# Five groups of experts instead of eight inside the first attention, taken by chunk; the causal mask added to the scores by VectorE

## The diff under test

It moves three groups (96 items) out of the first attention and into the second part, and takes two products per step off PE.

- Groups are now blocks of four batch rows of one chunk (`ORDER`), so that the tiles of a group lie together. Five groups (160 items) ride in the first attention, one item to every two steps, from step 24 of row 5 on: the product of an item at an even step, its four products at the odd step after it.
- In the first attention PE no longer makes the two mask products. DVE adds the mask to the diagonal of the scores in PSUM, waits for its own write, and takes the maximum.
- The second part has four steps of 16 items ahead of the attention, then 24 items in each of the steps i = 0 to 11: three to every four places k. The products of an item follow its hidden product by two items. So at the start of a step three hidden products and an item's four products stand ahead of the queries. Gates come in steps 0, 1, 3, 4, 5, 7, 8, 9 (before: 0, 2, 4, 6, 8), sums in 0, 2, 3, 4, 6, 7, 8, 10, 11, 12 (before: 1, 3, 5, 7, 9, 11).
- ACT copies the turned keys' rows straight into `kept`, and PE reads them there; the two POOL copies are gone.

```diff
-FIRST_ITEM_ROW, HIDDEN_AT = 3, (0, 2, 3, 5, 7)
-ROW_GROUPS = 8
+ORDER = [(0, 0), (1, 0), (0, 1), (1, 1), (0, 2), (1, 2), (0, 3), (1, 3)] + [(c, r) for c in (2, 3) for r in range(R)]
+EARLY = 5
+EARLY_ITEMS = 4 * E * EARLY
+FIRST_ITEM_STEP = 32 * 5 + 24
...
 def item_at(b, w, s):
-    if b < FIRST_ITEM_ROW or s not in HIDDEN_AT:
-        return None
-    return len(HIDDEN_AT) * (QUADS * (b - FIRST_ITEM_ROW) + w) + HIDDEN_AT.index(s)
+    g = STEPS * (QUADS * b + w) + s - FIRST_ITEM_STEP
+    return g // 2 if g >= 0 and g % 2 == 0 else None
...
             for e in range(2):
-                pe.matmul(s_bank[:, e, 0:width], t.q_stack[64 * e:64 * e + KS, par, u, qt * P:(qt + 1) * P],
-                          t.k_stack[64 * e:64 * e + KS, par, u, 0:width], start=True, stop=False, skip_group_check=True)
-            for e in range(2):
-                mm = pe.matmul(s_bank[:, e, width - P:width], t.ident16[:, :], t.causal16[:, :],
-                               start=False, stop=True, skip_group_check=True)
+                mm = pe.matmul(s_bank[:, e, 0:width], t.q_stack[64 * e:64 * e + KS, par, u, qt * P:(qt + 1) * P],
+                               t.k_stack[64 * e:64 * e + KS, par, u, 0:width], start=True, stop=True)
             mm.then_inc(s_scores, 1)
...
             dve.wait_ge(s_scores, 32 * b + 8 * w + s + 1)
+            diagonal = s_bank[:, :, qt * P:(qt + 1) * P]
+            dve.tensor_tensor(diagonal, diagonal, t.causal[:, :].unsqueeze(1).broadcast_to([P, 2, P]), ALU.add)\
+               .then_inc(s_causal, 1)
+            dve.wait_ge(s_causal, 32 * b + 8 * w + s + 1)
             dve.tensor_reduce(mx[:, w % 2, :, p, qt], s_bank[:, :, 0:(qt + 1) * P], AX.X, ALU.max)\
                .then_inc(s_tile_max, 1)
...
+    def index_at(self, k):
+        if self.items == 16:
+            return k if k < 16 else None
+        if self.items == 24:
+            return 3 * (k // 4) + k % 4 if k < 32 and k % 4 < 3 else None
+        return None
...
     for i in range(GROUPS + 1):
...
+        steps.append(Step(item + 64 + 24 * i, 24 if i < 12 else 0, summed=summed.get(i),
+                          keys=i + 3 if i < GROUPS - 3 else None, gates=gates.get(i),
+                          attend=i if i < GROUPS else None, finish=i - 1 if i > 0 else None))
...
         def pe_queries(pe, i):
-            pe.wait_ge(s_xs, i + 1)
             pe.wait_ge(s_m2_read, before_m2(i) + 1)
...
                 if k == 7 and keys is not None:
-                    a_copy(act, m.xn1_t2[:, :], m1[:, :], s_m1, fill_of["turn", keys], s_m1_read)
+                    if keys >= R:
+                        act.wait_ge(s_k, 4 * (keys - R + 1))
+                    a_copy(act, kept[:, keys % R, :], m1[:, :], s_m1, fill_of["turn", keys], s_m1_read)
...
                 if item is not None:
                     m.a_relu(act, item, h_bank[item % 2])
+                if item is not None and item % (E * F) == 1 and item > EARLY_ITEMS + 1:
+                    m.a_total(act, item // (E * F) - 1, y_bank)
...
         def p_step(pool, step, before):
...
+                    if item == step.first_item and item % (E * F) == 0 and before is not None and before.gates == x // E:
+                        m.p_weighted_rows(pool, x)
+                        m.p_weighted_rows(pool, x + 1)
```

More of the change, by code:

```diff
@@ L746, in pe_row @@
                     before, item = item_at(*step_before(b, w, s)), item_at(b, w, s)
-                    if before is not None and before < ROW_ITEMS:
+                    if before is not None and before < EARLY_ITEMS:
                         m.pe_expert(pe, before, y_bank)
-                    if item is not None and item < ROW_ITEMS:
+                    if item is not None and item < EARLY_ITEMS:
                         m.pe_hidden(pe, item, h_bank, item)
@@ L1166, in all_steps @@
-def all_steps():
-    half = lambda n: 32 * (ROW_GROUPS + 2) + 16 * n
-    steps = [Step(32 * ROW_GROUPS, 32, keys=0, gates=9),
-             Step(32 * (ROW_GROUPS + 1), 32, summed=8, keys=1, gates=10),
-             Step(half(0), 16, summed=9, keys=2)]
-    for i in range(GROUPS + 1):
-        step = Step(keys=i + 3 if i < GROUPS - 3 else None, attend=i if i < GROUPS else None, finish=i - 1 if i > 0 else None)
-        if i < 11:
-            step.first_item, step.items = half(i + 1), 16
-        if i % 2 == 0 and i <= 8:
-            step.gates = 11 + i // 2
-        if i % 2 == 1 and i <= 11:
-            step.summed = 10 + i // 2
-        steps.append(step)
+    def index_at(self, k):
[4 more added lines that the diff above has]
+        return None
@@ new lines, in hidden_at @@
+    def hidden_at(self, k):
+        n = self.index_at(k)
+        return None if n is None else self.first_item + n
+    def product_at(self, k):
+        n = self.index_at(k)
+        if n is None and self.items:
+            n = {16: {16: 16, 17: 17}, 24: {32: 24, 33: 25}}[self.items].get(k)
+        return None if n is None or n < 2 else self.first_item + n - 2
+def all_steps():
+    item = EARLY_ITEMS
+    steps = [Step(item, 16, keys=0, gates=6), Step(item + 16, 16, keys=1),
+             Step(item + 32, 16, summed=5, keys=2, gates=7), Step(item + 48, 16)]
+    gates = {0: 8, 1: 9, 3: 10, 4: 11, 5: 12, 7: 13, 8: 14, 9: 15}
+    summed = {0: 6, 2: 7, 3: 8, 4: 9, 6: 10, 7: 11, 8: 12, 10: 13, 11: 14, 12: 15}
+    for i in range(GROUPS + 1):
+        steps.append(Step(item + 64 + 24 * i, 24 if i < 12 else 0, summed=summed.get(i),
+                          keys=i + 3 if i < GROUPS - 3 else None, gates=gates.get(i),
+                          attend=i if i < GROUPS else None, finish=i - 1 if i > 0 else None))
@@ L1599, in a_step @@
             n2 = before_m2(i) - (0 if attend else 1) if finish else None
[L1600 removed]
+            if step.summed == GROUPS - 1:
                 m.a_total(act, step.summed, y_bank)
@@ L1634, in a_step @@
                     m.a_mask(act, m1, s_m1, fill_of["mask", step.gates], s_m1_read)
-                if k == 29 and step.gates is not None:
-                    m.a_expert_rows(act, step.gates)
                 if k == 31 and finish:
@@ L1658, in p_rstd, with p_step @@
             pool.tensor_tensor(nm[:, :], nm[:, :], r[:, :], ALU.mult).then_inc(s_rstd, 1)
-        def p_step(pool, step):
+        def p_step(pool, step, before):
             i = step.attend if step.attend is not None else GROUPS
             finish, keys = step.finish is not None, step.keys
-            first = step.first_item // F if step.items else None
-            ahead = range(first + 2, first + step.items // F + 2) if step.items else []
-            following = [x for x in ahead if x // E > first // E and step.gates is not None]
-            ahead = [x for x in ahead if x // E == first // E]
@@ L1667, in p_step @@
             norm2 = lambda n: p_rstd(pool, mv2, rstd2, shift2, s_var2, s_shift2, s_rstd2, 3 * (i - 1) + n)
-            if step.first_item == F * E * ROW_GROUPS:
-                m.p_weighted_rows(pool, first)
-                m.p_weighted_rows(pool, first + 1)
-            if step.attend is not None:
-                if i > 0:
-                    await_(pool, passed["pool"], s_k, 4 * i)
-                pool.tensor_copy(xs[:, :], kept[:, i % R, :]).then_inc(s_xs, 1)
-            for x in ahead[0:1]:
-                m.p_weighted_rows(pool, x)
@@ L1677, in p_step @@
-            if step.summed is not None:
-                m.p_sum_root(pool, step.summed)
-            if keys is not None:
-                if keys > 0:
-                    await_(pool, passed["pool"], s_xn1, keys)
-                p_rstd(pool, mv1, rstd1, shift1, s_var1, s_shift1, s_rstd1, keys + 1)
-            for x in ahead[1:2]:
-                m.p_weighted_rows(pool, x)
-            if keys is not None:
-                await_(pool, passed["pool"], s_m1_read, fill_of["turn", keys] + 1)
-                pool.tensor_copy(kept[:, keys % R, :], m.xn1_t2[:, :]).then_inc(s_keep, 1)
@@ L1738, in _ @@
             def _(pool):
-                for step in steps:
-                    p_step(pool, step)
+                for before, step in zip([None] + steps, steps):
+                    p_step(pool, step, before)
             @block.sync
```

90 lines of the change are left out of this document (43 added, 47 removed).

## The program it belongs to

```
L0 attention   per batch row: 16 heads of 8, causal over the 512 positions, weights with a spectral norm
L0 ffn         mixture of 8 experts, the best 2 per position: relu(x W1 + b1) W2 + b2, hidden width 512
L1 attention   over the batch axis: 16 "keys" per position, 16 heads, positions from summed sigmoid gates (CoPE)
L1 ffn         a wide relu layer, 64 x 16
```

## Where the time went without the edit

| | us |
|---|---|
| median of 3 runs (lowest, highest) | 3009.26 (3005.31, 3012.39) |
| the profiled execution | 3010.11 |
| its span, first to last instruction | 3008.3 |
| PE busy | 2251.4 (75%) |
| DVE busy | 1828.0 (61%) |
| ACT busy | 1114.0 (37%) |
| POOL busy | 789.9 (26%) |
| mean granted clock of PE | 0.856 |

### One profiled run, no edit

How to read it: one execution, slowest core, us unless ns; L and a number is a source line. 1 busy time by engine, 2 the same in 40 slices (tenths; PEclk the granted TensorE clock), 3 DMA queues, 4 the chain that set the end, 5 groups by cost and what they waited for, 6 DMA issues and landing times. The chain is left out here.

```text
span 3008.3 us, 39550 instructions
## 1 busy us (share of the span) xinstructions
PE 2251.4 (75%) x13325; PEld 1303.5 (43%) x13325; DVE 1828.0 (61%) x3363; ACT 1114.0 (37%) x2437; POOL 789.9 (26%) x1462
## 2 busy tenths in 40 slices
PE   3788999999999999998985675866676765444443
PEld 1233454545444454444663454544454543222222
DVE  3455444444444444441118887878888888888884
ACT  0334445555455555554332332233332333222212
POOL 3223333333333333323221213131221211111110
PEclk6588999999999999998997887878888887676666
DMA  5323222222321222200000000000000000000000
GB/s 135 75 55 74 58 48 57 58 58 58 72 51 46 45 58 48 58 16 15 29 29 29 0 32 4 4 32 4 29 4 4 32 4 4 2 3 4 4 4 7
DMA packets 87820, 101.31 MB, mean 34 GB/s; under 512 B 11065, under 2 KB 82369, under 8 KB 83521
## 3 DMA queue, kind: packets, MB, share of 16 engines
q1 hardware_dynamic: 80770, 94.42, 12.7%
q10 hardware_dynamic: 6848, 4.36, 0.6%
HBM read 68.35 MB, written 29.62 MB: 33 GB/s over the span
## 5 line engine op out<-in xcount | busy, mean ns | idle before, releaser
L758 DVE TENSOR_REDUCE maxima<-scores 128x2 f32<-128x1024 f32 (+3 forms) x512 | 421.9, 824 | 675.7 <-PE scores L631 674.3
L864 ACT ACTIVATE probs<-turned 128x512 f32<-128x512 f32 (+3 forms) x1024 | 391.1, 437 | 236.7 <-PE turned L649 159.6
L952 POOL TENSOR_SCALAR_AFFINE_SELECT probs<-probs 128x256 f32<-128x256 f32 x512 | 210.5, 411 | 784.5 <-ACT probs L864 780.5
L474 PEld LDWEIGHTS rest_bank<-w,hidden 128*128 128x128 f32 x2048 | 289.0, 209 | 89.3 <-issue 78.1
L474 PE MATMUL experts_bank<-w,hidden 128*128 128x128 f32 x2048 | 289.4, 284 | 21.6 <-ACT hidden L462 21.4
L474 PE MATMUL rest_bank<-w,hidden 128*128 128x128 f32 x2048 | 296.6, 293 | 8.6 <-ACT hidden L462 8.6
L462 ACT ACTIVATE hidden<-rest_bank 128x512 f32<-128x512 f32 x256 | 151.1, 596 | 372.2 <-PE rest_bank L456 247.8
L456 PE MATMUL rest_bank<-xe,w 128*128 128x512 f32 x512 | 273.4, 622 | 14.1 <-POOL xe L445 14.1
L474 PEld LDWEIGHTS experts_bank<-w,hidden 128*128 128x128 f32 x2048 | 250.0, 191 | 68.1 <-ACT hidden L462 42.2
L456 PE MATMUL hidden_bank<-xe,w 128*128 128x512 f32 x512 | 273.7, 616 | 0.0
L462 ACT ACTIVATE hidden<-hidden_bank 128x512 f32<-128x512 f32 x256 | 153.0, 598 | 253.7 <-issue 184.8
(11 more groups left out here) (233 smaller groups left out, 3541.5 us busy)
## 6 DMA issues: line engine op xcount, KB each, us to landing
mask_all<-mask_scratch SPq DMA_DIRECT2D x32, 1024.0 KB, 4.9
stack_q<-parts_q SPq DMA_DIRECT2D x96, 128.0 KB, 2.4
stack_k<-parts_k SPq DMA_DIRECT2D x96, 128.0 KB, 2.4
q_stack<-stack_q SPq DMA_DIRECT2D x32, 384.0 KB, 5.9
k_stack<-stack_k SPq DMA_DIRECT2D x32, 384.0 KB, 9.1
x<-in_L_attn_batch_dram SPq DMA_DIRECT2D x16, 256.0 KB, 5.5
w<-in_L_ffn_W_dram ACTq DMA_DIRECT2D x16, 256.0 KB, 3.2
out_dram<-x SPq DMA_DIRECT2D x16, 256.0 KB, 2.3
```

Source lines behind the costliest of these rows:

```text
L474: mm = pe.matmul(bank[:, n * P:(n + 1) * P], m.hidden[:, q % 4, n * P:(n + 1) * P], t.w2[:, k, :], start=False, stop=(k == E * F - 1), ski ...
L758: dve.tensor_reduce(mx[:, w % 2, :, p, qt], s_bank[:, :, 0:(qt + 1) * P], AX.X, ALU.max)\
L864: act.activation(probs[:, 2 * p + e, KEYS_AT[kt]:KEYS_AT[kt] + width], st_bank[:, e, 0:width], ACT.Exp, scale=SCALE).then_inc(s_exp, 1)
L952: pool.affine_select(out=diagonal, in_=diagonal, compare_op=ALU.is_ge, fill=0.0, base=0, pattern=[[0, 2], [1, P]], channel_multiplier=-1). ...
```

## On the chip

The edit saved 2.7% of the run time.

The changed kernel takes 2930.25 us (median of 3 runs, 2925.99 to 2930.79) against 3009.26: a ratio of 0.9734, 95% interval 0.9711 to 0.9757. The forecast was 2945 us, 2865 to 3000. The profiled execution took 2930.79 us, its span 2929.1, 79.2 less than before.

What follows compares the result with a forecast made beforehand. PE was taken to pace the first attention's item rows; second-part steps had PE gaps and DVE waits. First attention -107, to first queries -28, step 0 +3, steps 1 to 12 +67: -65 from 3010.1, giving 2945 us, range 2865 to 3000.

Steps and rivals of the forecast that it cites:

- One of the prediction's own signs of being wrong: Second part: the forecast is wrong if DVE waits over 5 us a step for the turned result or the keys.
- 4.2 + 4: Item rows, first attention: 4.2 us a row of PE waits in the scores loop, plus 4 for DVE's other work.
- The rival of a lost clock: Item rows lose the full clock: some 130 us instead of 76 at half clock; slower, chance 0.04.
- I take **70 us**, between 64 and the 75.1 of row 0: First attention, rows without items: 70 us each, from even steps +2, odd steps -5, DVE's other work 1 to 2 back.
- a PE with less to do may be granted less clock: First attention, rows without items: with less PE work the clock may fall below row 2's; no separate size given.
- PE alone, the faster rival: First attention: loop waits hide behind PE's work; item rows 67.3 us, rows without items 66, about 2850 us; chance 0.15.
- I take 3: Second part, steps 1 to 11: eight more items cost 3 us a step, between 0.9 and 13.8; +33 in all.
- The turned result came late: End of a second-part step: six more products delay it 5.2 us against slack of 4.6, so 0.6 shows.
- the keys' wait: Second part: about one and a half more items queue ahead of the keys' products, where DVE already waits; 2.5 us.
- The heads of steps 4 and 8: Second part: a group begins, POOL weights its first rows late, queries come 10 to 13 us later; +6 each, +12 together.
- three more gates and three more sums: Second part, steps 1 to 12: three more gates cost +12 and three more sums, at 3.4 each, +10.
- the dense stretch's 1.73: Ahead of the second part's first queries: an item takes 1.73 us, so 16 fewer give -28; -35 at 2.2 each.

## Looking back

### Why the prediction was right, point by point

| term | forecast | measured |
|---|---|---|
| rows 0 to 2 | -1 | +19.0 (row 1 alone +14.7) |
| rows 3 and 4 | -26 | -15.4 |
| row 5 | -10 | -3.0 |
| rows 6 to 14 | -64 | -74.6 |
| row 15 | -8 | -13.2 |
| ahead of row 0 | +2 | +1.0 |
| to the first queries | -28 | -34.4 |
| step 0 | +3 | +2.5 |
| steps 1 to 12 | +67 | +39.1 |

The time fell in the range, 15 us below the forecast, and that is in part luck: rows 0 to 2 missed by +20 us and steps 1 to 12 by -28, and the errors cancelled. One of the prediction's own signs of being wrong was seen: DVE waits 5.5 us a step for keys and values, over the 5 that it set. The sign was badly set, for the wait was 5.0 before, and it grew by 0.5 where 2.5 was forecast.

**Rows with items: right, by parts that were off.** Four items less gave 83.2 - 73.7 = 9.5 us a row (forecast 8.8; the mask stays on PE there). PE's mask products cost 73.7 - 69.3 = 4.4, not 7.0; PE's busy time falls by as much between these two runs, 643.26 to 601.88 us over nine rows or 4.6 a row. The windows over rows 6 to 14 with the mask on PE and with none, and PE's wait for the maxima in the second:

```profile
520.30:1183.90 663.60, 643.26 (x4857) 331.27 (x4856) 338.05 (x741) 359.41 (x886) 254.16 (x570) 1.00 0.25 57
```

```profile
522.10:1145.80 623.70, 601.88 (x4281) 304.05 (x4281) 340.74 (x741) 356.41 (x886) 254.37 (x570) 1.00 0.27 61
```

```profile
PE scores L624 <- DVE maxima L751: 5.3, 8, 1.0
```

The add costs 74.9 - 69.3 = 5.6, not 4.2 + 4: PE's wait for the maxima is 43.3 us over nine rows against these 5.3, 4.2 a row as forecast, which leaves 1.4 for DVE's other work where 4 were charged. Both sizes were too big, and by luck their difference, +1.2, is the forecast's +1.2. So the mask's move, which the prediction booked as a small loss in these rows, is one. The rival of a lost clock did not come: 0.99 with 16 items. Row 15 gave 5 us more than was put, with PE busy 9.8 us less; no run prices that term by itself.

**Rows without items: the step that failed** is "I take **70 us**, between 64 and the 75.1 of row 0". They take 75, the bound taken from row 0. The prediction let the odd steps win 5 us back by the mask's 0.33 us each and charged the even ones 2 for the loop. With the mask on PE rows 2 to 4 took 69.3, 67.7 and 71.3 us, with none 68.5, 68.1 and 68.4: taking the products off wins 1.1 us a row, not 5, while the clock falls from between 0.71 and 0.78 to about 0.6. And the two runs with the add taken away or its loop broken show that the loop costs 5 to 9 us in each of these rows, not 2. Row 1 was booked in one term with rows 0 and 2, though its 32 products of 512 columns hang on the clock: the sentence that "a PE with less to do may be granted less clock" had no price, and a filler that raises the clock again wins back 12 of the 14.7 us there. PE alone, the faster rival, is what two pairs of banks made of rows 2 to 4: 66 to 68 us, where that rival said 66. In rows with items the run without the mask comes nearest to it: 69.3 us, where it said 67.3.

**Steps 1 to 12: the terms were too high.** "I take 3" for eight items: thinning them takes 19.5 us off, most of it where a sum stands and none where gates stand alone, and it takes it from the two waits named. A quarter of their products' work stayed, so I estimate 19.5 / 0.75 = 26 us for all of it, 2.4 a step: not far off. The turned result came late, as said, by 5.4 us over ten steps, 0.5 a step (0.6 forecast); thinning takes 1.0 a step off the keys' wait, where 2.5 was put. The heads of steps 4 and 8 were put at +6 each; against steps 3 and 7 they show 3.3 and 2.8, and weighting early takes away 4.8 and 4.9 but gives 2 back in the step before. That leaves 39 - 26 - 6 = 7 us (13.5 if the quarter left costs nothing) for three more gates and three more sums, put at 12 and 10: by this remainder, the term that failed here. The steps point to the gates: they were priced at 3.9 as if prices added up, and beside a sum they cost 94.65 - 93.4 = 1.2 (steps 3 and 7 against the mean of 2, 6, 10 and 11), while steps with gates alone became 2 us shorter. A sum was not too dear: beside gates it costs 94.65 - 89.2 = 5.4, and 3.4 was put. The copies off the queries' way were costed at nothing; put back, they slow no step.

**To the first queries:** -33.3 of the -34.4 lie between first item and queries, that is 2.1 us for each of the 16 items, near the upper price of the earlier trace rows and not the dense stretch's 1.73. The whole stretch goes by the same price: 172.9 / 80 and 139.6 / 64 are both 2.2 us an item.

### What to carry to other kernels

A producer and a consumer that share one buffer make a loop: an operation put into it is paid wherever the loop sets the pace, whatever engine has room (5 to 7 of the add's 15 us a row in rows 2 to 4). There a second pair of banks brought 7 to 9 us a row, the mask back on PE 4 to 7. Price each half of a change with the other left out: here one half earned the 79 us and 55 more, and the other gave those 55 back, though by itself it costs 14. And a price read between two steps holds for that pair: gates at 3.9 us cost 1.2 beside a sum, a sum at 2.4 to 4.4 cost 5.4 beside gates.
